# Cross-attention operand loads: one row order for q and k, contraction over 72 and 75 rows, no large memsets

**Profiler page.** The page is one execution under the profiler, slowest core; times in us unless marked ns, Lnnn a source line. Parts: engine busy times, 40 slices in busy tenths (PEclk is TensorE's granted clock), DMA queues, the critical chain, the costliest instruction groups (busy, mean ns, idle before and its releaser), DMA issues.

```text
span 194.3 us, 3461 instructions; the slowest of 8 cores (186.0 to 194.3 us)
## 1 busy us (share of the span) xinstructions
PE 163.3 (84%) x1188; PEld 103.2 (53%) x1188; DVE 130.9 (67%) x323; ACT 111.1 (57%) x268; POOL 73.7 (38%) x124
## 2 busy tenths in 40 slices
PE   6497978789478849999189999399999999999994
PEld 2375747555355527565144554157764466535573
DVE  5986999798659946789147896356776551459420
ACT  3129578693336925799146858333768775483420
POOL 8926939979346977555300320520001000000000
PEclk9969699996969975999759999958999999999999
DMA  4899924104211121511203263101012000000000
GB/s 54 252 302 311 313 63 123 29 23 116 94 67 30 49 84 48 148 23 28 100 24 84 67 165 74 71 13 54 0 57 75 12 0 29 3 2 0 0 27 27
DMA packets 9812, 14.77 MB, mean 76 GB/s; under 512 B 1619, under 2 KB 8163, under 8 KB 9123
## 3 DMA queue, kind: packets, MB, share of 16 engines
q1 hardware_dynamic: 9795, 14.55, 25.8%
HBM read 11.49 MB, written 2.88 MB: 74 GB/s over the span
## 4 chain that ended last, share of the span: by engine, by line
PE 46%; DMA 21%; DVE 11%; ACT 8%; POOL 5%; issue 5%; SPq 2%; POOLq 0%; ACTq 0%
DMA qs<-q_parts 16%; PE L L713 7%; PE O L637 7%; PE S L597 6%; PE T L623 5%; PE L L693 4%; PE L L524 3%; PE L L683 3%; DVE sig L1298 3%; DMA q_parts<-q_part 3%; DVE xhat L1292 2%; PE L L703 2%; DMA o_scratch<-o_sb 2%; PE T L693 2%; PE S L683 2%
## 5 line engine op out<-in xcount | busy, mean ns | idle before, releaser
L1442 DVE TENSOR_REDUCE mx<-S 128x2 f32<-128x512 f32 x64 | 41.9, 684 | 24.9 <-PE S L597 24.2
L924 ACT ACTIVATE pr<-T 128x512 f32<-128x512 f32 x64 | 35.9, 597 | 13.3 <-PE T L623 12.9
L597 PE MATMUL S<-ks,qs 125*128 125x256 bf16 x128 | 26.5, 308 | 16.1 <-DMA qs<-q_parts 11.4
L597 PEld LDWEIGHTS S<-ks,qs 125*128 125x128 bf16 x128 | 11.8, 108 | 26.6 <-DMA qs<-q_parts 12.3
L623 PE MATMUL T<-qs,ks 128*128 128x256 bf16 x128 | 24.7, 296 | 1.0 <-DMA qs<-mT 0.5
L637 PE MATMUL O<-pr,vaug 128*32 128x256 f32 x256 | 18.0, 401 | 0.0
L623 PEld LDWEIGHTS T<-qs,ks 128*128 128x128 bf16 x128 | 12.1, 107 | 9.2 <-ACT pr L924 3.4
L713 PE MATMUL L<-w,e 128*128 128x256 f32 x64 | 14.9, 381 | 0.3 <-ACT e L984 0.3
L713 PEld LDWEIGHTS L<-w,e 128*128 128x128 f32 x64 | 11.7, 190 | 1.9 <-ACT e L984 0.5
L484 PE MATMUL S<-qs 128*128 128x512 bf16 x32 | 10.5, 463 | 1.7 <-POOL qs L1063 1.7
L693 PE MATMUL L<-w,xnT 128*128 128x512 f32 x24 | 11.6, 605 | 0.4 <-ACT s_sb L968 0.4
(11 more groups left out here) (219 smaller groups left out, 343.5 us busy)
## 6 DMA issues: line engine op xcount, KB each, us to landing
w<-in_w SPq DMA_DIRECT2D x3, 1024.0 KB, 13.1
ks<-k_parts SPq DMA_DIRECT2D x4, 576.0 KB
qs<-q_parts SPq DMA_DIRECT2D x8, 288.0 KB
k_parts<-c_part SPq DMA_DIRECT2D x12, 64.0 KB, 2.8
q_parts<-q_part SPq DMA_DIRECT2D x12, 64.0 KB, 2.1
o_scratch<-o_sb SPq DMA_DIRECT2D x6, 128.0 KB, 2.4
num_den<-o_scratch SPq DMA_DIRECT2D x12, 64.0 KB
x_tiles<-in_x SPq DMA_DIRECT2D x4, 128.0 KB, 7.8
```

Source lines behind the costliest of these rows:

```text
L597: last = nc.tensor.matmul(s_bank[h % 2][:, qc * D:(qc + 1) * D], qs[0:MAX_ROW, b % RING, HEADS[h], qc * P:(qc + 1) * P], ks[0:MAX_ROW, b % ...
L924: nc.scalar.activation(pr[:, h // 4, h % 4, :, :].rearrange("p l q -> p (l q)"), t_bank[h % 2][:], ACT.Exp, scale=SCALE_X).then_inc(exp_do ...
L1442: nc.vector.tensor_reduce(mx[:, b, 2 * HEADS[h]:2 * HEADS[h] + 2], s_bank[h % 2][:].rearrange("p (c l) -> p c l", c=2), AX_X, ALU.max).the ...
```

**Old kernel.**

- time, median of 3 runs: 197.24 us (196.55 to 197.55)
- profiled execution, its own time: 196.38 us
- its span, slowest core / fastest core: 194.3 / 186.0 us
- TensorE matmul busy: 163.3 us, 84%
- VectorE busy: 130.9 us, 67%
- GpSimd busy: 73.7 us, 38%
- row maxima L1442 (VectorE): 41.9 us in 64, idle before them 24.9 us
- share of the chain that ended last, DMA `qs<-q_parts`: 16%
- q part stores, median issue to landing: 2.1 us
- memset of `ks` / of most of `qs` (GpSimd): 5.36 / 4.37 us

**Computes.**

```python
x = x + self_attention(layernorm(x))      # 16 heads, gates, per-row entropy terms, Wo, bo
# cross attention: q = layernorm(x), k = v = ctx, no projections
qh = q.reshape(B, 8, dq, Lq)              # dq = 64 / 8 = 8 tokens, Lq = 256 channels
kh = k.reshape(B, 8, dq, Lk)
qk = einsum("bhdq,bhdl->bhql", qh, kh) / sqrt(dq)
x = x + gamma * einsum("bhql,bhdl->bhdq", softmax(qk), vh)
x = x + top2_of_8_experts(layernorm(x))   # d_model 256, d_ff 128
```

**Modification.** The q parts are stored as [part, token] and loaded with the DRAM row outermost and its three copies inside, in one transfer of 24 DRAM rows as before. The k parts are stored as [token, part] and loaded in three transfers of 24 rows each. The order of the 72 product rows changes alike in both. The rows of maximum and minus one move from 125 to 127 to 72 to 74, the scores contract over 72 rows and the transposed scores over 75, and the two large memsets with their waits go. The operand of the `keep_clock` matmuls becomes `y_out`, cleared at the start, in place of a slice of `qs`.

```diff
-    "clear_ks": [53],
-    "clear_qs": [128],
...
-    MAX_ROW = P - PARTS
+    MAX_ROW = ROWS
+    LAST_ROW = ROWS + PARTS
...
-    qp_dram = nc.dram_tensor("q_parts", [TILES, DX, PARTS, 2 * HX, D], ...)
-    kp_dram = nc.dram_tensor("k_parts", [TILES, PARTS, DX, 2 * HX, D], ...)
+    qp_dram = nc.dram_tensor("q_parts", [TILES, PARTS, DX, 2 * HX, D], ...)
+    kp_dram = nc.dram_tensor("k_parts", [TILES, DX, PARTS, 2 * HX, D], ...)
...
+        zeros = y_out[:].rearrange("p b c -> p (b c)").bitcast(BF16)
...
             def load_k(u):
...
-                else:
-                    sp.wait_ge(ks_cleared, 1)
-                sp.dma_start(ks[0:ROWS, b0:b0 + 2, :, :].rearrange("p b h c -> p (b h c)"),
-                             bass.AP(a.tensor, a.offset, [[row, PARTS * DX], [0, PARTS], [1, row]])).then_inc(k_loaded[u], 16)
+                for i in range(PARTS):
+                    sp.dma_start(ks[i * PARTS * DX:(i + 1) * PARTS * DX, b0:b0 + 2, :, :].rearrange("p b h c -> p (b h c)"),
+                                 bass.AP(a.tensor, a.offset, [[row, PARTS * DX], [1, row]])).then_inc(k_loaded[u], 16)
...
             def load_q(b):
...
-                else:
-                    sp.wait_ge(qs_cleared, 1)
-                             bass.AP(a.tensor, a.offset + half * HX * D, [[0, PARTS], [row, PARTS * DX], [1, HX * D]])).then_inc(q_loaded[b], 16)
+                             bass.AP(a.tensor, a.offset + half * HX * D, [[row, PARTS * DX], [0, PARTS], [1, HX * D]])).then_inc(q_loaded[b], 16)
...
-                sp.dma_start(qs[MAX_ROW:P, b % RING, :, :]...
+                sp.dma_start(qs[MAX_ROW:LAST_ROW, b % RING, :, :]...
...
-                zeros = qs[:, RING - 1].rearrange("p h c -> p (h c)")
...
-                    last = nc.tensor.matmul(t_bank[h % 2][:, lc * D:(lc + 1) * D], ks[:, b % RING, HEADS[h], lc * P:(lc + 1) * P],
-                                            qs[:, b % RING, HEADS[h], :], start=True, stop=True)
+                    last = nc.tensor.matmul(t_bank[h % 2][:, lc * D:(lc + 1) * D], ks[0:LAST_ROW, b % RING, HEADS[h], lc * P:(lc + 1) * P],
+                                            qs[0:LAST_ROW, b % RING, HEADS[h], :], start=True, stop=True)
...
-            nc.gpsimd.memset(qs[:, RING - 1].rearrange("p h c -> p (h c)").bitcast(F32), 0.0).then_inc(zeros_ready, 1)
-                nc.gpsimd.memset(qs[:, 0:RING - 1].rearrange("p b h c -> p (b h c)").bitcast(F32), 0.0).then_inc(qs_cleared, 1)
-                nc.gpsimd.memset(ks[:].rearrange("p b h c -> p (b h c)").bitcast(F32), 0.0).then_inc(ks_cleared, 1)
+            nc.gpsimd.memset(y_out[:].rearrange("p b c -> p (b c)"), 0.0).then_inc(zeros_ready, 1)
```

More of the change, by code:

```diff
@@ L224, in decoder_kernel @@
     x1_before = [None, None, 0, 2]
-    qp_dram = nc.dram_tensor("q_parts", [TILES, DX, PARTS, 2 * HX, D], BF16, kind="Internal").ap()
-    kp_dram = nc.dram_tensor("k_parts", [TILES, PARTS, DX, 2 * HX, D], BF16, kind="Internal").ap()
+    qp_dram = nc.dram_tensor("q_parts", [TILES, PARTS, DX, 2 * HX, D], BF16, kind="Internal").ap()
+    kp_dram = nc.dram_tensor("k_parts", [TILES, DX, PARTS, 2 * HX, D], BF16, kind="Internal").ap()
     o_dram = nc.dram_tensor("o_scratch", [B, P, D], F32, kind="Internal").ap()
@@ L338, in decoder_kernel @@
         bv_ready, bias_ready = sm("bv_ready"), sm("bias_ready")
-        zeros_ready, qs_cleared, ks_cleared = sm("zeros_ready"), sm("qs_cleared"), sm("ks_cleared")
+        zeros_ready = sm("zeros_ready")
         dve_own, act_own, pool_own = sm("dve_own"), sm("act_own"), sm("pool_own")
@@ L390, in load_ones @@
                 sp.wait_ge(ones_done, 1)
-                sp.wait_ge(ks_cleared, 1)
-                sp.dma_start(ks[MAX_ROW:P, :, :, :].rearrange("p b h c -> p (b h) c"),
+                sp.dma_start(ks[MAX_ROW:LAST_ROW, :, :, :].rearrange("p b h c -> p (b h) c"),
                              minus_ones[:].unsqueeze(1).to_broadcast([PARTS, RING * HX, D])).then_inc(ones_in, 16)
@@ L397, in store_k @@
                 for i in range(PARTS):
-                    sp.dma_start(kp_dram[u, i].rearrange("d h c -> h d c"), cp[:, u % 2, i, :]).then_inc(kp_stored[u], 16)
+                    sp.dma_start(kp_dram[u, :, i].rearrange("d h c -> h d c"), cp[:, u % 2, i, :]).then_inc(kp_stored[u], 16)
             def load_k(u):
@@ L415, in store_q @@
                     sp.wait_ge(qp_ready, PARTS * u + i + 1)
-                    sp.dma_start(qp_dram[u, :, i].rearrange("d h c -> h d c"), qp[:, u, i, :]).then_inc(qp_stored[u], 16)
+                    sp.dma_start(qp_dram[u, i].rearrange("d h c -> h d c"), qp[:, u, i, :]).then_inc(qp_stored[u], 16)
             def load_q(b):
@@ L428, in load_q @@
                 sp.dma_start(qs[0:ROWS, b % RING, :, :].rearrange("p h c -> p (h c)"),
-                             bass.AP(a.tensor, a.offset + half * HX * D, [[0, PARTS], [row, PARTS * DX], [1, HX * D]])).then_inc(q_loaded[b], 16)
+                             bass.AP(a.tensor, a.offset + half * HX * D, [[row, PARTS * DX], [0, PARTS], [1, HX * D]])).then_inc(q_loaded[b], 16)
             def load_m(b):
                 sp.wait_ge(mT_ready, b + 1)
-                sp.dma_start(qs[MAX_ROW:P, b % RING, :, :].rearrange("p h (c q) -> p (h c) q", c=2),
+                sp.dma_start(qs[MAX_ROW:LAST_ROW, b % RING, :, :].rearrange("p h (c q) -> p (h c) q", c=2),
                              mT[:, b % 2, :]).then_inc(m_loaded[b], 16)
@@ L588, in cross_scores @@
                 v = HX * b + h
-                if v == 0:
-                    pe.wait_ge(ks_cleared, 1)
                 if h == 0:
                     pe.wait_ge(q_loaded[b], 16)
-                    pe.wait_ge(k_loaded[b // 2], 16)
+                    pe.wait_ge(k_loaded[b // 2], 16 * PARTS)
                 if v >= 2:
@@ L1061, in _ @@
             tt = nc.gpsimd.tensor_tensor
-            nc.gpsimd.memset(qs[:, RING - 1].rearrange("p h c -> p (h c)").bitcast(F32), 0.0).then_inc(zeros_ready, 1)
-            def clear_qs():
-                nc.gpsimd.memset(qs[:, 0:RING - 1].rearrange("p b h c -> p (b h c)").bitcast(F32), 0.0).then_inc(qs_cleared, 1)
-            def clear_ks():
-                nc.gpsimd.memset(ks[:].rearrange("p b h c -> p (b h c)").bitcast(F32), 0.0).then_inc(ks_cleared, 1)
+            nc.gpsimd.memset(y_out[:].rearrange("p b c -> p (b c)"), 0.0).then_inc(zeros_ready, 1)
             def fill_vaug():
@@ L1241, in _ @@
                         normalise_x(u)
[L1242 to L1245, removed]
                 for _ in due(slot, "fill_vaug"):
```

**Effect.** Run time went down by 8.5%.

The changed kernel takes 180.19 us (median of ten runs, 178.47 to 184.78) against 196.66 us for the kernel before in the same rounds: a ratio of 0.9154, 95% interval 0.9086 to 0.9221, 16.5 us less.

The account below looks back on a forecast made before the run. TensorE's waits for q loads were taken as the bound: 10 of 14.9 us of idle gained, perhaps 1 us from the clock, at most 0.5 from memsets, added k-load issue mostly hidden. Forecast 187.5 us, range 183.5 to 192.5.

Parts of the forecast that it names:

- Main cause: Before the scores matmul, TensorE idles for q loads on about three of sixteen engines; 24 rows outermost saves some 4 us each.
- two thirds of 14.9 us of idle: TensorE's idle before the first scores: 10 us counted as gain, since row maxima and softmax chains of later tiles bind sooner.
- may give back 1 us: After the longest wait, 3.4 us run at a granted clock of 0.50; removing the wait may return 1 us.
- Fewer contraction rows leave a matmul at its 256 columns: nothing: In the scores matmuls, contracting over fewer rows was claimed to change no time, each matmul staying at 256 columns.
- the strongest way to the other side: Matmuls of 72 and 75 rows draw a lower granted clock, costing more than loads give: about 200 us; slower 0.05.
- At most 0.5 us: Two large memsets, 5.36 and 4.37 us, leave GpSimd, which is not the bound there: gain at most 0.5 us.

**Why the prediction was right in direction and too small.**

**Main cause, right.** The forecast said that TensorE waits for q loads which run on about three of sixteen DMA engines, since their source has 3 outermost, and that 24 outermost would cure it. With the row order and the loads alone changed the kernel took 180.3 us, as much less as with the full change (180.2 against 196.7); with only the old order and loads put back into the changed kernel it took 194.4. Writing each q load of the old kernel as three plain transfers of 24 rows, with no new order at all, gave 181.8. So the main cause of the measured gain is the outermost count of the q load: TensorE's idle in front of the scores fell from 13.2 to 2.8 us (means over the cores) with the order and the loads alone changed. Behind this stands a rule of the Trainium skill, "DMA: Bandwidth & Descriptors", section "Why a DMA increments its semaphore by 16 and not by 1": the engines that take part are the largest number up to 16 which divides the outermost counts of both sides. The traces agree at the low end: 72 and 3 gave a DMA share of 0.19, about three engines, and a fill by transfers over 53 rows, a prime, gave 0.07, about one. For 72 and 24 the rule makes it 12; other transfers overlapped that load (share 0.51 while it was in flight), so no run here shows the 12.

**The size of it, too small: the step that failed.** The forecast counted two thirds of 14.9 us of idle, 10 us, on the ground that VectorE's row maxima and the softmax chains would bind sooner, and "may give back 1 us" for the clock. With the order and the loads alone changed, means over the cores: the span fell by 14.2 us, TensorE's busy time by 4.9 and its idle by 9.3. The idle was judged nearly right in size, but not for the reason given: 13.2 us in front of the scores became 2.8, the waits for the row maxima stayed at 1.1 and 1.2 us, and what came back were waits for the result of self attention (1.6 to 3.1 us) and for the normalised input (1.0 to 1.7). That part of the number is luck. The mis-sized term is the clock: 4.9 us instead of 1. Only one stretch at half clock had been read, from 98 to 101.4 us; in fact 10 of the 40 slices of the slowest core's span had a granted clock below 0.9 before and 3 with the loads changed, and the mean over the cores went from 0.935 to 0.978.

**"Fewer contraction rows leave a matmul at its 256 columns: nothing", wrong.** A single scores matmul has the same duration at the full clock (fastest 269 or 270 ns, median 273 or 274 ns, before and after), as the forecast says, but the narrow ones lower the granted clock. The kernel before with 72 and 75 rows alone took 199.6 us, 1.6% more, at a mean clock of 0.900 against 0.935; with the memsets and the new loads in both, the narrow contraction took the clock from 0.978 to 0.940 and TensorE's busy time from 154.8 to 160.4 us. This is the mechanism named as the strongest way to the other side, about 200 us; it is real, but it costs about 3 us with the old loads, and with the new ones 4.6 us of the mean span (in time more: the same execution took 187.3 us, against 180.3 with the wide contraction), not more than the loads give.

**"At most 0.5 us" for the memsets, wrong.** The forecast asked whether GpSimd was the bound and did not ask who else stands still while it clears. VectorE did: an operation over 5 elements a partition took 5.26 us, until the memset of `ks` had ended, and one over 256 took 3.43 us. Putting both memsets back into the changed kernel moved the first store of q parts from 38.5 to 43.5 us and left the part of the span behind it as it was (138.2 and 137.9 us). The Trainium skill, "SBUF — State Buffer", section "SBUF: two separate sides", says that VectorE, in its two-port modes among others, and GpSimd share a pair of ports under an exclusive lock, which whoever starts first holds for the whole instruction; the trace agrees for these `tensor_scalar` operations (0.16 and 0.51 us without the memsets), though it does not show their mode. Cut into pieces of about 0.5 us the memsets let one through after 0.57 us, but another waited 4.75 us across almost a whole series, which a lock for each instruction alone does not settle.

**How the errors met.** Without the memsets the first store of q parts comes 5.0 us earlier; in the profiled executions the narrow contraction takes 4.6 us of this lead back. In five executions of the full change 1.5 us of it are left on the mean core (span 174.5 us against 176.0 with the loads alone changed), but its cores lie further apart, and the slowest one, which is the time, is no earlier: 177.5 against 177.7 us. So the full change is no faster than the loads alone, and the miss is that of the loads. They gave 9.3 us of idle and 4.9 us of clock instead of 10 and 1, and besides brought the cores closer together: over ten executions of the kernel before and three with the loads changed, the mean span fell by 13.8 us (189.8 to 176.0) and the slowest core's by 16.3 (194.0 to 177.7). Why the cores lie closer is not shown. The clock alone would have brought the forecast from 187.5 to about its lower bound, 183.5 us; the 2.5 us by which the slowest core gained more carried it below.

**What stays open.** No run has both the wide contraction and the full lead. The nearest, the memsets in pieces with the wide contraction, took 179.0 us with 2.9 us of the lead kept. As a time it does not stand clear of the full change (180.2 us); as a mean span it stands clear of the loads alone (172.6 to 174.5 us in six executions against 175.5 to 176.3 in four), so a lead of this size survives when the contraction is wide. Whether the full 5.0 us would is not timed. Why fewer rows lower the clock isn't shown either, only that they do.

**What to carry to other kernels.**

Look at the outermost count of both sides of a transfer before anything else: a broadcast of 3 or a prime number of rows puts it on a few engines, which the profile shows as a DMA share near 1/16 or 3/16 while the load runs alone (0.07 and 0.19 here). When a wait in front of TensorE is taken away, price the granted clock behind every such wait, not only behind the longest. A memset on GpSimd is not free because GpSimd is idle: look at what VectorE does in the same microseconds, and time each part of a bundled change, since two of them may cancel.

**What the runs showed of the hardware that was not expected.**

- Contraction over 72 and 75 instead of 125 and 128 rows, the added rows being zeros: granted clock 0.79 against 0.97 as the mean of the cores from 50 to 75 us, the kernels the same but for a small tile that some filler matmuls read; without that difference, in the kernel before, 0.900 against 0.935 over the span. With the scores alone narrow the time lies in between (183.1 us against 180.3).
- A transfer with 53 rows outermost, alone, moved 24 GB/s at a DMA share of 0.07, and the next issues on its queue took 57.6 and 53.5 us. Split into 5 and 48 rows, the fill and the loads beside it had a share of 1.03 from 15 to 40 us (194 GB/s), where over 53 rows the same stretch had 0.35 (122 GB/s).
- A VectorE operation over 5 elements a partition took 5.26 us beside one GpSimd memset of 5.36 us. Beside ten memsets of about 0.5 us in a row another took 4.75 us.
